# A two-layer graph and attention block: other owners and another order of small steps around the attentions, and more filler products

### What is the reference?

```python
pooled = x.mean(axis=1)
h = jax.nn.gelu(pooled @ router_w1.T + router_b1, approximate=False)
route = jax.nn.softmax(h @ router_w2.T + router_b2, axis=-1)
idx_s = jnp.argmax(route[:, :K], axis=-1)
idx_t = jnp.argmax(route[:, K:], axis=-1)
...
qkv = jnp.einsum('btd,bed->bte', xn, W) + in_b[idx][:, None, :]
q, k, v = jnp.split(qkv, 3, axis=-1)
...
att = jax.nn.softmax(jnp.einsum('bthd,bshd->bhts', q, k), axis=-1)
o = jnp.einsum('bhts,bshd->bthd', att, v).reshape(B, T, D)
return jnp.einsum('btd,bod->bto', o, out_w[idx]) + out_b[idx][:, None, :]
```

### What does the change do?

ScalarE takes over the copy of the last head's transposes and makes the copy of the first sums ahead of its last quarters; VectorE inverts the second sums in the place of that copy. The quarters behind the heads are dealt out anew, with a list of its own for the spatial attention, which now also holds the temporal queries' and keys' quarters. One quarter of the spatial values gets its low part from VectorE, and the spatial low queries and keys alternate. The two bias rows are added to each other first, and the degrees are summed ahead of the diagonal. The last output tile is added and stored in two halves. The fillers go from 4 to 5 between the poolings and from 8 to 16 ahead of the spatial queries.

```diff
@@ -139,7 +139,8 @@
 
 TURN = turns()
 ATTENTIONS = ["ffn", "sp", "tm", "cr"]
-QUARTERS_BEHIND = [[], [0], [], [1], [2], [3], [4], [5, 6, 7]]
+QUARTERS_BEHIND = [[], [0], [1], [2], [3], [], [], [4, 5, 6, 7]]
+SPATIAL_QUARTERS = [[0], [1, 2], [3], [4, 5], [6], [7], [], range(8, 16)]
 LOWS_BY_VECTOR, LOWS_BY_POOL = ["ffn", "cr"], ["sp", "tm"]
 SPLIT_SCORES = ["ffn", "sp", "cr"]
 
@@ -189,7 +190,7 @@
 
 LOW_ON_VECTOR = [4 * WEIGHTS.index(w) + c for w, cs in (("mix_v", (1, 3)), ("mix_k", (2, 3)), ("mix_q", (1, 3)), ("ffn_q", (3,)), ("ffn_k", range(DC)),
                                                         ("sp_q", (3,)),
-                                                        ("sp_k", range(DC))) for c in cs]
+                                                        ("sp_k", range(DC)), ("sp_v", (3,))) for c in cs]
 LOW_ON_POOL = [k for k in range(4 * len(WEIGHTS)) if k not in LOW_ON_VECTOR]
 
 HIGH = both("xT0", "mix.oT", "xT1", "xT2", "g.msg", "per.oT")
@@ -526,10 +527,12 @@
                         for b in range(2):
                             sp.dma_start(omega[64 * b:64 * b + 64, i, 64 * b:64 * b + 64], omegas[i, :, :])\
                               .then_inc(params_loaded, 16)
-            for t in range(NT):
-                sp.wait_ge(out_ready, t + 1)
-                sp.dma_start(out[t * P:(t + 1) * P, :], ZN[:, t, :]).then_inc(out_stored, 16)
-            sp.wait_ge(out_stored, 16 * NT)
+            sp.wait_ge(out_ready, 1)
+            sp.dma_start(out[0:P, :], ZN[:, 0, :]).then_inc(out_stored, 16)
+            for i in range(2):
+                sp.wait_ge(out_ready, 2 + i)
+                sp.dma_start(out[P:2 * P, i * N:(i + 1) * N], ZN[:, 1, i * N:(i + 1) * N]).then_inc(out_stored, 16)
+            sp.wait_ge(out_stored, 16 * 3)
 
 
         @block.tensor
@@ -1134,7 +1137,7 @@
                           pool_t[:, t, 0:1].broadcast_to([P, DC]), start=False, stop=t == NT - 1, skip_group_check=True)
 
             pool_tokens(0)
-            keep_warm(4)
+            keep_warm(5)
             pool_tokens(1).then_inc(full_of("r1.sum"), 1)
             keep_warm(2)
             router_hidden(1)
@@ -1143,7 +1146,7 @@
             turn_chunks("xT3", turned, ZN, LN_Z, 0)
             router_logits(1)
             turn_chunks("xT3", turned, ZN, LN_Z, 1)
-            keep_warm(8)
+            keep_warm(16)
             routed_halves("sp_q", XT, lambda i: pe.wait_ge(split_high, 1 + i), lambda i: pe.wait_ge(split_low, 2 + i))
             for j in range(2):
                 per_feature("sp_k", XT, j)
@@ -1393,11 +1396,12 @@
                     if p == HP:
                         ahead_of_last()
                     for h in pair_of(p - 1):
+                        if h == H - 1:
+                            invert_sums(1)
+                            continue
                         w = 3 * P if causal else 4 * P
                         filled(dve, f"{name}.t{h}")
                         v.tensor_copy(PT[:, h % 4, 0:w], bank(f"{name}.t{h}")[:, 0:w]).then_inc(read_of(f"{name}.t{h}"), 1)
-                        if h == H - 2:
-                            invert_sums(1)
                 behind_probs()
                 for j in range(2):
                     dve.wait_ge(acc_full, 2 * a + j + 1)
@@ -1533,10 +1537,11 @@
                 last = v.tensor_tensor(adj[:, t, :], bank("cntT")[:, t * N:(t + 1) * N], cnt[:, t, :], ALU.max)
             last.then_inc(read_of("cntT"), 1)
             stored(dve, "cntT")
+            link(v.tensor_reduce(deg[:, :], adj[:, :, :], AX.X, ALU.add))
+            v.tensor_scalar(deg[:, :], deg[:, :], 1.0, None, ALU.add).then_inc(deg_ready, 1)
             for t in range(NT):
                 last = v.tensor_tensor(adj[:, t, token(t)], adj[:, t, token(t)], ident[:, :], ALU.add)
             link(last)
-            v.tensor_reduce(deg[:, :], adj[:, :, :], AX.X, ALU.add).then_inc(deg_ready, 1)
             dve.wait_ge(dinv_ready, 1)
             for t in range(NT):
                 last = v.tensor_scalar(adj[:, t, :], adj[:, t, :], dinv[:, t:t + 1], None, ALU.mult)
@@ -1550,7 +1555,7 @@
                 stored(dve, job)
 
 
-            dve.wait_ge(biases_added, 2 * NT)
+            dve.wait_ge(biases_added, 1 + NT)
             for t in range(NT):
                 add_to_x(f"mix_p.{t}")
             for t in range(NT):
@@ -1720,6 +1725,7 @@
             dve.wait_ge(scol_loaded, 16)
             v.tensor_scalar(scol[:, DC:2 * DC], scol[:, DC:2 * DC], SCALE, None, ALU.mult).then_inc(key_bias, 1)
             dve.wait_ge(key_bias, 1)
+            weight_low("sp_v")
             for j in range(2):
                 job = f"sp_q.{j}"
                 dve.wait_ge(q_high, 2 * SPLIT_SCORES.index("sp") + j + 1)
@@ -1728,7 +1734,6 @@
                     last = v.scalar_tensor_tensor(QR[1][:, c, :], bank(job)[:, f * N:(f + 1) * N], scol[:, c:c + 1],
                                                   QR[0][:, c, :].bitcast(F32), ALU.add, ALU.subtract)
                 last.then_inc(read_of(job), 1)
-            for j in range(2):
                 key_low("sp", j, lambda c: scol[:, DC + c:DC + c + 1])
             value_row(0, "sp_v")
 
@@ -1789,10 +1794,12 @@
                 link(v.tensor_copy(chunks(G[0], j), gf[j % 4]))
                 v.tensor_tensor(chunks(G[1], j), gf[j % 4], chunks(G[0], j).bitcast(F32), ALU.subtract)\
                     .then_inc(split_low, 1)
-            for t in range(NT):
-                job = f"down.{t}"
-                filled(dve, job)
-                v.tensor_tensor(ZN[:, t, :], bank(job)[:, :], X[:, t, :], ALU.add).then_inc(out_ready, 1)
+            filled(dve, "down.0")
+            v.tensor_tensor(ZN[:, 0, :], bank("down.0")[:, :], X[:, 0, :], ALU.add).then_inc(out_ready, 1)
+            filled(dve, "down.1")
+            for i in range(2):
+                cs = slice(i * N, (i + 1) * N)
+                v.tensor_tensor(ZN[:, 1, cs], bank("down.1")[:, cs], X[:, 1, cs], ALU.add).then_inc(out_ready, 1)
 
 
         @block.scalar
@@ -1855,6 +1862,12 @@
                 w = H if u < 2 else NT * N
                 s.activation(PT[:, u, 0:w], PT[:, u, 0:w], ACT.Exp)
                 s.activation(PR[:, u, :], PR[:, u, :], ACT.Exp).then_inc(phi_exp, 1)
+
+            def sums_copied(name, j):
+
+                job = f"{name}.r{j}"
+                filled(act, job)
+                s.copy(O[:, j, :], bank(job)[:, :]).then_inc(read_of(job), 1)
 
             def attention(name, *meanwhile):
 
@@ -1871,14 +1884,16 @@
                     last.then_inc(read_of(f"{name}.s{h}"), 1)
                     if name == "tm" and h == H - 1:
                         spatial_high()
-                    for n in QUARTERS_BEHIND[h]:
+                    if h == H - 1:
+                        if a:
+                            lows_there(act, ATTENTIONS[a - 1], 1)
+                        sums_copied(name, 0)
+                        w = 3 * P if causal else 4 * P
+                        filled(act, f"{name}.t{h}")
+                        s.copy(PT[:, h % 4, 0:w], bank(f"{name}.t{h}")[:, 0:w]).then_inc(read_of(f"{name}.t{h}"), 1)
+                    for n in (SPATIAL_QUARTERS if name == "sp" else QUARTERS_BEHIND)[h]:
                         round_quarter(quarters[n])
-                if a:
-                    lows_there(act, ATTENTIONS[a - 1], 1)
-                for j in range(2):
-                    job = f"{name}.r{j}"
-                    filled(act, job)
-                    s.copy(O[:, j, :], bank(job)[:, :]).then_inc(read_of(job), 1)
+                sums_copied(name, 1)
                 for j in range(2):
                     act.wait_ge(acc_read, 1 + NT * a + j + 1)
                     s.copy(by_pairs(OT[0], j), O[:, j, :]).then_inc(heads_high, 1)
@@ -2036,11 +2051,9 @@
             weight_high("sp_v")
             act.wait_ge(scol_loaded, 16)
             query_high("sp", lambda c: scol[:, c:c + 1])
-            weight_high("tm_q")
             act.wait_ge(key_bias, 1)
             key_high("sp", lambda c: scol[:, DC + c:DC + c + 1])
-            weight_high("tm_k")
-            attention("sp", "tm_v", "sp_o")
+            attention("sp", "tm_q", "tm_k", "tm_v", "sp_o")
             act.wait_ge(tcol_loaded, 16)
             for j in range(2):
                 filled(act, f"tm_k.{j}")
@@ -2156,13 +2169,15 @@
             make(g.memset(omega[:, :, :], 0.0))
             assert made[0] == ALL_CONSTS
             weight_low("mix_p")
-            pool.wait_ge(hots_plain, len(PLAIN_ORDER))
-            for i, name in enumerate(("gnn", "mix_p")):
+            for name in ("gnn", "mix_p"):
                 slot = BIAS_ROWS.index(name)
                 pool.wait_ge(row_loaded[slot % ROWS], 16 * (slot // ROWS + 1))
-                for t in range(NT):
-                    g.tensor_tensor(X[:, t, :], X[:, t, :], row(name), ALU.add).then_inc(biases_added, 1)
-                    pool.wait_ge(biases_added, NT * i + t + 1)
```

(6 more changed lines are left out.)

### What does the profiler show before the change?

The page is one execution under the profiler, slowest core; times in us unless marked ns, Lnnn a source line. Parts: engine busy times, 40 slices in busy tenths (PEclk is TensorE's granted clock), DMA queues, the critical chain, the costliest instruction groups (busy, mean ns, idle before and its releaser), DMA issues. The chain is left out here.

```text
span 332.9 us, 6455 instructions
## 1 busy us (share of the span) xinstructions
PE 318.9 (96%) x2219; PEld 273.1 (82%) x2219; DVE 226.5 (68%) x426; ACT 196.2 (59%) x467; POOL 192.1 (58%) x169
## 2 busy tenths in 40 slices
PE   7999999999999999999979899999999998999996
PEld 7788786789776899977979678878899767999884
DVE  4999988759686603586597685075438888999700
ACT  3898979146993524344369992565827782675200
POOL 4878715136990673600256996474767891689900
PEclk9999999999999999999999999999999999999999
DMA  7970460039993161000049998054343652100000
GB/s 231 374 289 0 154 237 0 2 113 324 349 388 125 43 191 30 24 2 0 0 141 306 368 389 289 2 158 128 95 128 127 186 169 59 32 2 0 3 32 32
DMA packets 25842, 45.93 MB, mean 138 GB/s; under 512 B 3794, under 2 KB 3794, under 8 KB 25810
## 3 DMA queue, kind: packets, MB, share of 16 engines
q1 hardware_dynamic: 25522, 45.47, 41.0%
q10 hardware_dynamic: 288, 0.05, 0.1%
HBM read 44.99 MB, written 0.52 MB: 137 GB/s over the span
## 5 line engine op out<-in xcount | busy, mean ns | idle before, releaser
L2111 POOL TENSOR_TENSOR wl<-wraw,wh 128x512 fp32r<-128x512 f32 x120 | 162.0, 1350 | 58.6 <-ACT wh L1810 49.3
L1810 ACT ACTIVATE wh<-wraw 128x512 fp32r<-128x512 f32 (+1 forms) x136 | 78.3, 629 | 17.9 <-PE bank L570 6.9
L579 PE MATMUL bank<-XT,wh 128*128 128x256 f32 x208 | 51.4, 285 | 0.0
L579 PE MATMUL bank<-XT,wl 128*128 128x256 f32 x208 | 50.8, 283 | 0.0
L579 PEld LDWEIGHTS bank<-XT,wh 128*128 128x128 f32 x208 | 39.8, 191 | 1.1 <-issue 0.9
L579 PEld LDWEIGHTS bank<-XT,wl 128*128 128x128 f32 x208 | 39.8, 191 | 0.0
L2101 POOL TENSOR_TENSOR rstd<-ve,half 128x1 f32<-128x1 f32 x14 | 8.3, 596 | 45.4 <-DVE ve L1206 42.0
L1869 ACT ACTIVATE PR<-bank,nmax 128x256 f32<-128x256 f32 (+1 forms) x64 | 28.8, 464 | 5.9 <-DVE nmax L1384 3.0
L586 PE MATMUL bank<-XT,wh 128*128 128x256 f32 x208 | 28.7, 283 | 0.0
L586 PEld LDWEIGHTS bank<-XT,wh 128*128 128x128 f32 x208 | 26.6, 192 | 0.0
L566 PE MATMUL bank<-wh,XT 128*128 128x512 f32 x56 | 22.7, 406 | 0.7 <-POOL wl L2111 0.7
(11 more groups left out here) (322 smaller groups left out, 716.4 us busy)
## 6 DMA issues: line engine op xcount, KB each, us to landing
wraw<-in_weights SPq DMA_DIRECT2D x88, 256.0 KB, 5.1
wraw<-in_sp_w SPq DMA_DIRECT2D x28, 256.0 KB, 3.7
wraw<-in_ffn_w SPq DMA_DIRECT2D x24, 256.0 KB, 5.0
wraw<-in_tm_w SPq DMA_DIRECT2D x16, 256.0 KB, 5.6
rslot<-in_rows SPq DMA_DIRECT2D x9, 256.0 KB, 6.6
X<-in_x SPq DMA_DIRECT2D x2, 256.0 KB, 3.2
router_w<-in_routers SPq DMA_DIRECT2D x1, 512.0 KB
out<-ZN SPq DMA_DIRECT2D x2, 256.0 KB, 2.0
```

The costliest lines, as they stand in the source:

```text
L579: mm(ps[:, f * N:(f + 1) * N], part[:, token(2 * (j % 2) + f)], src[0][:, c, :], start=begin, stop=False, skip_group_check=True)
L1810: s.activation(parts(k)[0], raw(k, choice), ACT.Copy, scale=scale).then_inc(high_done, 1)
L2111: g.tensor_tensor(lo, raw(k, choice), hi.bitcast(F32), ALU.subtract).then_inc(low_done[0], 1)
```

### What were the times without the change?

| what | before |
|---|---|
| median of 3 runs | 335.53 us (334.78 to 337.05) |
| profiled execution, time / span | 334.69 us / 332.9 us |
| TensorE (PE) busy | 318.9 us, 96% |
| VectorE (DVE) busy | 226.5 us, 68% |
| ScalarE (ACT) busy | 196.2 us, 59% |
| GpSimd (POOL) busy | 192.1 us, 58% |
| granted TensorE clock | 1.00 |

### Did it help?

New time over old: 1.0051, so slower.

The changed kernel took 336.99 us (median of 20 runs), the kernel before 335.17 us (20 runs): a ratio of 1.0051, 95% interval 1.0031 to 1.0071. One of the 20 runs, of 355.5 us at a granted clock of 0.848, was a slow one and is left out of the ratio. The profiled execution took 336.29 us with a span of 334.4 us, against 334.69 us and 332.9 us, at granted clocks of 0.999 and 1.000. It is a small loss, of 1.5 us in the span.

The account below looks back on a forecast made before the run. TensorE, busy 96% of the span at a clock of 1.00, was taken to set the time. Terms 0.2 - 0.5 - 0.6 + 2.0 made about 1 us more: no change, 336.4 us, range 333.6 to 338.6 us.

Parts of the forecast that it names:

- way to the other side: ScalarE's roundings at the attention ends finish in time, the 1.5 us is kept whole: 333.2 us; faster by over 1%: 0.07.
- The main cause it named: Ends of first and last attention: ScalarE rounds four quarters before copying the second sums; together 2.0 us lost.
- The fillers are free: Ahead of the spatial queries: eight more fillers end about 169.55 us, before the rounded query quarter at 169.73 us.
- The pair between the poolings: Added filler between the poolings: an eighth of 1.95 us, costing 0.24 us at most.
- The ends of the first and the cross attention lose about 1 us each: Output projections wait for ScalarE's copies and four roundings; about 1 us lost at each end, together 2.0 us.
- The chain of copies and roundings: Cross attention's end, ScalarE from 269.83 us: copies, four roundings, high heads, ending about 274.6 us; the cast ended at 273.45 us.
- The two waits ahead of the spatial attention give 1.5 us, of which 0.5 us is kept: Removes waits for low keys (1.0 us) and last low part of spatial values (0.5 us); ScalarE's extra roundings leave 0.5 us.
- The degree sum and the split store give 0.3 us each: Earlier degree sum and split last store: about 0.3 us saved each, an estimate.
- The moved roundings cost only among the spatial heads and at the two projections: Rounding costs counted: eight quarters instead of four among six spatial heads, 0.56 us each, and 2.0 us at the ends.

### Why the prediction held, and which of its terms did not

The forecast was no change, 336.4 us, about 1 us more than before; measured were 336.99 us, inside its range, and 1.0051 times the time before. (Its sum of 1.1 us, added to the 335.53 us known then, gives 336.6 us, and its way to the other side 333.6 us instead of 333.2 us; neither slip matters to the outcome.) The main cause it named is the largest loss that the runs show, though not the only one. **At the ends of the first and the cross attention ScalarE rounds four weight quarters, 2.19 us, between the copy of the last transposes and the copy of the second sums, and the high heads that the output projection reads come behind that copy.** TensorE waited 1.10 us ahead of each projection where it had waited 0.27 us. With these roundings moved behind the high heads in these two attentions, and nothing else changed, the ratio to the kernel before went from 1.0051 to 1.0005; with the ends and the dealing of all attentions but the spatial one as before it went to 0.9957. In executions at a granted clock of 0.998 or more the median span fell from 334.7 us to 333.2 us and to 331.6 us, against 332.8 us before the change.

Term by term, in differences of TensorE's starts between the two traces, changed kernel minus kernel before (a plus is later). The degree sum, the store and the spatial attention's steps were not undone one by one; their sizes are read from the two traces:

- *The fillers are free.* Held. The eight more took 1.79 us of a wait of 2.13 us and left 0.34 us. Put alone into the kernel before they gave 0.9979 (0.9956 to 1.0002) at the same span of 332.9 us. The pair between the poolings cost nothing, where 0.24 us at most had been forecast.
- *The ends of the first and the cross attention lose about 1 us each.* Held, a little too high: 0.82 us at the first (from -0.50 us at its last value products to +0.32 us at the projection) and 0.82 us at the cross attention (from +0.07 to +0.89 us). The chain of copies and roundings was forecast to end with the cast at about 274.6 us; it ended at 274.34 us, and the product started at 274.59 us.
- *The two waits ahead of the spatial attention give 1.5 us, of which 0.5 us is kept.* Held: 1.74 us came (from +0.31 to -1.43 us), and 0.4 us was left when the second transposes began. The rest went to waits for ScalarE's exponentials, which now have more roundings among them, as forecast. Its timeline, then TensorE's, in the spatial attention after:

```profile
188.67 1.17 ACT L1817 ACTIVATE wh<-wraw 128x512 fp32r<-128x512 f32 x2
...
190.88 0.98 PE L867 MATMUL bank<-KR,QR 64*128 64x256 f32 x12 [0.78 <-ACT PR L1882]
192.31 1.06 PE L888 MATMUL bank<-ident,PR 128*128 128x128 f32 x8 [0.45 <-ACT PR L1882]
```

- *The degree sum and the split store give 0.3 us each.* Mis-sized, both; the forecast had no row for either. The graph product came 0.89 us earlier: its wait of 0.80 us for the scaled adjacency went altogether, because the degree sum, begun at 54.61 us before and at 53.34 us after, no longer stood behind the addition of the diagonal (1.23 us). The store gave 0.07 us: from the last product's start to the end of the span it was 3.61 us and is 3.54 us.
- *The moved roundings cost only among the spatial heads and at the two projections.* This step failed, twice. The prediction saw that more quarters among the spatial heads would hold the exponentials up, but not that moving three quarters one head forward does the same in the first and the cross attention: TensorE lost 0.56 us there (-0.93 to -0.37 us) and 0.32 us (-0.12 to +0.20 us). With the old dealing alone put back, the span fell from 334.4 to 333.4 us, 0.80 us of it in these two places. And the forecast stopped at the projection, while the late second copy went on into VectorE. Timelines of VectorE and of GpSimd behind the cross attention, first before, then after:

```profile
274.07 1.70 DVE L1409 SCALAR_TENSOR_TENSOR OT<-O,OT 128x512 fp32r<-128x512 f32 x2
275.69 1.28 DVE L1763 TENSOR_TENSOR XN<-XN,rslot 128x512 f32<-128x512 f32 x2
277.68 0.69 DVE L1768 TENSOR_TENSOR XN<-bank,XN 128x512 f32<-128x512 f32 x1 [0.70 <-PE bank L570]
...
270.60 4.01 POOL L2111 TENSOR_TENSOR wl<-wraw,wh 128x512 fp32r<-128x512 f32 x3 [0.15 <-ACT wh L1810]
```

```profile
273.93 0.69 DVE L1409 TENSOR_TENSOR O<-bank,O 128x512 f32<-128x512 f32 x1 [1.56 <-ACT O L1870]
274.53 2.38 DVE L1413 SCALAR_TENSOR_TENSOR OT<-O,OT 128x512 fp32r<-128x512 f32 x2
276.84 2.38 DVE L1768 TENSOR_TENSOR XN<-XN,rslot 128x512 f32<-128x512 f32 x2
279.25 0.69 DVE L1773 TENSOR_TENSOR XN<-bank,XN 128x512 f32<-128x512 f32 x1
...
271.94 6.13 POOL L2124 TENSOR_TENSOR wl<-wraw,wh 128x512 fp32r<-128x512 f32 x4 [3.88 <-ACT wh L1817]
```

Before, VectorE was ready 0.70 us ahead of the projection's first tile. After, it began later, and its two pairs of operations took 4.76 us instead of 2.98 us beside GpSimd's four low parts, so the tile waited for VectorE, and TensorE's turning ahead of the MLP lost another 0.67 us (+0.89 to +1.56 us).

The terms then read: -0.89 for the graph; +0.56 and +0.32 for the dealing; +0.82 and +0.82 for the ends; +0.67 behind the cross attention; -1.74 + 1.33 in and ahead of the spatial attention (from -1.43 to -0.10 us); together +1.9 us, where the last product shows +1.57 us (small steps of 0.15 us and less between the stages make up the rest). The forecast's mechanism at the ends was right, but that its total came so near is luck: a loss of 1.5 us that it had not counted was partly met by a graph gain 0.6 us larger, ends 0.4 us cheaper and fillers 0.2 us cheaper than it had counted.

### What carries over to other kernels?

Work that is put into an engine's idle time has to be put where the next thing that others wait for is not ready yet: three roundings ahead of both copies cost nothing here, four between them cost 0.8 us at each end. It matters what the waiting engine has left to do: eight roundings (4.27 us) between the same copies cost nothing at the spatial attention's end, where TensorE had products of the next stage to make, and four cost 0.8 us where the output projection was next. When work is moved off one engine (here a copy of 0.68 us off VectorE), look at what stands behind it on the engine that takes it, and follow the delayed result past its first reader. A filler in a measured wait was free here where it ended before the wait did; whether it also brings something has to be measured apart from the rest of the change.

### What did the runs show of the hardware?

VectorE's two additions of SBUF tensors behind the cross attention (XN and a bias row, 128x512) took 0.68 us each before, with GpSimd idle. After, the first ran beside GpSimd's last low part and took 1.77 us, and the second, begun when GpSimd was done, took 0.68 us; of GpSimd's four low parts the first two took 1.28 us, as before, and the last two, which met VectorE's operations, 1.73 and 1.62 us. With the ends and the dealing of all attentions but the spatial one as before both additions took 0.68 us again. The Trainium skill, on the page "SBUF — State Buffer" in the section "SBUF: two separate sides", says that VectorE and GpSimd share a pair of SBUF ports under an exclusive lock, so that an operation of VectorE with two SBUF inputs blocks against a GpSimd operation that reads SBUF. The trace agrees: the slow addition ended at 278.61 us, 0.54 us behind GpSimd's last low part (271.94 + 6.13 = 278.07 us), about as if it had begun when that was done; VectorE's multiplication ahead of it ended 0.55 us behind the low part before (276.92 and 276.37 us).

The longer fillers fit their wait at a granted clock of 1.00. In two profiled executions, of the kernel with ends and dealing undone and of the one with the roundings behind the high heads in three attentions, the clock was at the lower of its two levels (0.50, 1.2 GHz) from about 164 to 169 us; it had fallen from 1.00 between 162 and 164 us, in the pooling products and the short fillers between them. There the 32 filler records took 5.03 and 4.98 us, and the query products started at 172.10 and 171.90 us, right behind them, instead of 169.7 us in the kernel before. No profiled execution shows the shorter fillers at that level, so how far the longer ones lengthen such an execution stays open.

Falls of the clock were rarer with the longer fillers. The mean granted clock was 0.998 or more in 9 of 12 runs of the kernel before with the longer fillers alone, and in 2 of the 23 runs of the kernel before that were timed beside it. At that clock the two have about the same span (332.6 and 332.8 us), so what the fillers gain, if the ratio of 0.9979 (0.9956 to 1.0002) is a gain, comes with the clock. In the changed kernel it was 8 of 20 runs, and 2 of 7 with the fillers put back, too few to tell. Where in the runs without a trace the clock fell is not on record.
